# 25 tiles of 256 rows and 21 of 128 rows in place of 39 tiles of 256 rows for the expert products of a macaron block, with half sequence and row in one table word

### What is the reference?

```python
def ffn(x, router_w, router_b, w1, b1, w2, b2):          # x: 4 x 1024 x 128
    topk_val, topk_idx = jax.lax.top_k(x @ router_w.T + router_b, 2)
    weights = jax.nn.softmax(topk_val)
    def expert(xf, wa, ba, wb, bb):                        # wa: 1024 x 128, wb: 128 x 512
        h1, h2 = jnp.split(xf @ wa.T + ba, 2, axis=-1)
        return (jax.nn.silu(h1) * h2) @ wb.T + bb
    ...  # each token: the sum of its two experts' outputs, weighted

x = x + 0.5 * ffn(layernorm(x))
x = x + recurrence(layernorm(x))
x = x + 0.5 * ffn(layernorm(x))
```

### What was edited?

NTILE is 46: the first 25 tiles (NFULL) have 256 rows, the others 128. The table counts in units of 128 rows, and the last rows of each expert are listed in single units. For the first 25 tiles the half sequence and the row are one table word that SyncE takes apart in registers; for the others all half sequences are awaited once. Padding blocks are 128 rows, and one goes with every other load. The instructions of a tile take 128 or 256 columns. The diff, cut to its core:

```diff
@@ -18,7 +18,9 @@
 NE, HID, TOPK = 8, 512, 2
 HB = HID // P
 SLOT = 256
-NTILE = TOPK * TOK // SLOT + NE - 1
+NFULL = (TOPK * TOK - NE * (SLOT - 1) + SLOT - 1) // SLOT
+NUNIT = TOPK * TOK // P + NE - 1
+NTILE = NFULL + NUNIT - 2 * NFULL
 REG = TOK + SLOT
 ROWW = P + 2
 WS = 16.0
...
@@ -51,6 +54,7 @@
 NOWHERE = HALVES * AT_HALF + NE * NE * REG + NE - 1
 ALL_SENT = (TOPK * GT * (BATCH - 2) - AHEAD_2 - 1) // 2
 LATE_SENT = max(BURSTS)
+ROWS_UP = AT_HALF // NE
 HALF = SEQ // 2
 CHUNK = 4
 NC = SEQ // CHUNK
...
@@ -363,6 +365,14 @@
             if not (isinstance(value, int) and value <= 0):
                 eng.wait_ge(semaphore, value)
+        def rows_in(t):
+            return SLOT if t < NFULL else P
+        def sent_y(f, t):
+            each = lambda n: sum(16 * rows_in(u) // P for u in range(t % OUTS, n, OUTS))
+            return f * each(NTILE) + each(t)
         def expert_tiles(f, tile):
...
@@ -416,38 +426,44 @@
                 def pad(e):
                     row0 = sp.value_load(pad_i[0:1, f, e:e + 1], min_val=0, max_val=NE * REG - SLOT)
-                    sp.dma_start(rows_dram[f][bass.ds(row0, SLOT), :].rearrange("(p r) w -> p r w", r=2),
-                                 padrow[:, :, :]).then_inc(s_pad, 16)
+                    sp.dma_start(rows_dram[f][bass.ds(row0, P), :], padrow[:, :]).then_inc(s_pad, 16)
                 def pad_end():
-                    sp.dma_start(rows_dram[f][NE * REG:NE * REG + SLOT, :].rearrange("(p r) w -> p r w", r=2),
-                                 padrow[:, :, :]).then_inc(s_pad, 16)
+                    sp.dma_start(rows_dram[f][NE * REG:NE * REG + P, :], padrow[:, :]).then_inc(s_pad, 16)
                 def load(t, n, dma):
                     if f > 0 and t == KNOWN:
                         sp.wait_ge(s_tab, 3)
-                    row0 = sp.value_load(toff_i[0:1, f, t:t + 1], min_val=0, max_val=NE * REG)
-                    halves = sp.value_load(half_i[0:1, f, t:t + 1], min_val=1, max_val=HALVES)
-                    sp.wait_ge(s_rows[f], halves)
-                    if t == FIRST_OF[HALVES - 1]:
+                    if t < NFULL:
+                        found = sp.value_load(toff_i[0:1, f, t:t + 1], min_val=ROWS_UP, max_val=HALVES * ROWS_UP + NE * REG)
+                        row0 = sp.snap(nc.s_assert_within(found & (ROWS_UP - 1), 0, NE * REG))
+                        sp.wait_ge(s_rows[f], sp.snap(found >> (ROWS_UP.bit_length() - 1), min_val=1, max_val=HALVES))
+                    else:
+                        row0 = sp.value_load(toff_i[0:1, f, t:t + 1], min_val=0, max_val=NE * REG)
+                    if t == NFULL:
+                        sp.wait_ge(s_rows[f], HALVES)
                         sp.wait_ge(s_pad, 16 * (NE + 1) * (f + 1))
                     wait(sp, s_up[HB - 1], n(1 - STEP))
-                    sp.dma_start_transpose(xt_t[:, t % STEP, :, :], halves_dram[f][bass.ds(row0, SLOT), 0:2 * P])\
+                    sp.dma_start_transpose(xt_t[:, t % STEP, :, 0:rows_in(t)],
+                                           halves_dram[f][bass.ds(row0, rows_in(t)), 0:2 * P])\
                         .then_inc(s_xt[t % STEP], 16)
-                    wait(sp, s_ysent[t % OUTS], 32 * sent_before(f, t + OUTS - METAS, OUTS))
-                    sp.dma_start(meta[:, t % METAS, :, :],
-                                 rows_dram[f][bass.ds(row0, SLOT), P:].rearrange("(r p) w -> p r w", p=P))\
+                    if f > 0 or t >= METAS:
+                        used = t - METAS if t >= METAS else NTILE - METAS + t
+                        at = f if t >= METAS else f - 1
+                        sp.wait_ge(s_ysent[used % OUTS], sent_y(at, used) + 16 * rows_in(used) // P)
+                    sp.dma_start(meta[:, t % METAS, 0:rows_in(t) // P, :],
+                                 rows_dram[f][bass.ds(row0, rows_in(t)), P:].rearrange("(r p) w -> p r w", p=P))\
                         .then_inc(s_meta[t % STEP], 16)
-                    if f > 0 and t == KNOWN - NE:
+                    first_pad = STEP + 1 if f == 0 else KNOWN - NE
+                    if t == KNOWN - NE and f > 0:
                         sp.wait_ge(s_ends, 1)
-                    first_pad = STEP if f == 0 else KNOWN - NE
-                    if first_pad <= t < first_pad + NE:
-                        pad(t - first_pad)
+                    if t in range(first_pad, first_pad + 2 * NE, 2):
+                        pad((t - first_pad) // 2)
                     if t == STEP:
                         pad_end()
                     if f > 0 and t == RANKED + 2:
...
@@ -540,7 +556,7 @@
             def landed(f, t):
-                pool.wait_ge(s_ysent[t % OUTS], 32 * (sent_before(f, t, OUTS) + 1))
+                pool.wait_ge(s_ysent[t % OUTS], sent_y(f, t) + 16 * rows_in(t) // P)
                 pool.sem_inc(s_landed, 1)
             for f in range(2):
...
@@ -673,16 +689,16 @@
                 if half == 0:
                     wait(act_e, s_down, n(1 - BUFS))
-                nc.scalar.copy(acth[:, t % BUFS, 2 * half:2 * half + 2, :],
-                               act[:, 2 * half:2 * half + 2, :]).then_inc(s_acth[half], 1)
+                nc.scalar.copy(acth[:, t % BUFS, 2 * half:2 * half + 2, 0:rows_in(t)],
+                               act[:, 2 * half:2 * half + 2, 0:rows_in(t)]).then_inc(s_acth[half], 1)
             def weighted(f, t, n, dma):
                 act_e.wait_ge(s_meta[t % STEP], dma(STEP, 16))
-                wait(act_e, s_ysent[t % OUTS], 32 * sent_before(f, t, OUTS))
+                wait(act_e, s_ysent[t % OUTS], sent_y(f, t))
                 act_e.wait_ge(s_down, n(1))
-                for r in range(2):
+                for r in range(rows_in(t) // P):
                     ins = nc.scalar.mul(yout[:, t % OUTS, r, :], y_ps[t % 2][:, r * P:(r + 1) * P],
                                         meta[:, t % METAS, r, 1:2])
                 ins.then_inc(s_yout, 1)
...
@@ -925,27 +941,35 @@
                 dve.wait_ge(s_cnt, n + 1)
                 halves, segs = 2 * seqs, 2 * seqs * NE
-                ends = segs + (1 if seqs == BATCH else 0)
                 counts = count_bank(n)[:, 0:segs].rearrange("p (g e) -> p g e", e=NE)
                 numbers = count_i[:, 0:halves, :]
-                yield from linked(V.tensor_tensor(numbers, counts, round_up[:, 0:halves, :], ALU.add))
+                ins = V.tensor_copy(numbers, counts)
                 if seqs == BATCH:
                     V.tensor_scalar(needed_i[:, :, :], counts.rearrange("p (g c) e -> p c g e", c=2)[:, 1, 0:LATE, :],
-                                    float(SLOT - 1), None, ALU.add)
-                yield from linked(V.tensor_scalar(numbers, numbers, SLOT.bit_length() - 1, None, ALU.logical_shift_right))
-                yield from linked(V.tensor_copy(whole[:, 1:halves + 1, :], numbers))
+                                    float(P - 1), None, ALU.add)
+                    ins = V.tensor_scalar(count_i[:, HALVES, :], counts[:, HALVES - 1, :], float(P - 1), None, ALU.add)
+                yield from linked(ins)
+                ins = V.tensor_scalar(numbers, numbers, SLOT.bit_length() - 1, 1, ALU.logical_shift_right,
+                                      ALU.logical_shift_left)
+                if seqs == BATCH:
+                    ins = V.tensor_scalar(count_i[:, HALVES, :], count_i[:, HALVES, :], P.bit_length() - 1, None,
+                                          ALU.logical_shift_right)
+                    halves, segs = HALVES + 1, NSEG
+                yield from linked(ins)
+                ends = segs + (1 if seqs == BATCH else 0)
+                yield from linked(V.tensor_copy(whole[:, 1:halves + 1, :], count_i[:, 0:halves, :]))
                 flat = whole[:, :, :].rearrange("p g e -> p (g e)")
                 yield from linked(V.tensor_tensor(fresh[:, 0:segs], flat[:, NE:NE + segs], flat[:, 0:segs], ALU.subtract))
                 yield from linked(V.tensor_tensor_scan(first[:, 1:segs + 1], ones32[:, 0:segs], fresh[:, 0:segs], 0.0,
                                                        ALU.mult, ALU.add))
                 yield from linked(V.tensor_tensor(behind[:, 0:segs], flat[:, 0:segs], first[:, 0:segs], ALU.subtract))
-                yield from linked(V.scalar_tensor_tensor(shift_of[:, 1:ends + 1], behind[:, 0:ends], float(NE * SLOT),
+                yield from linked(V.scalar_tensor_tensor(shift_of[:, 1:ends + 1], behind[:, 0:ends], float(NE * P),
                                                          place[:, 0:ends], ALU.mult, ALU.add))
                 yield from linked(V.tensor_tensor(step_of[:, 0:ends], shift_of[:, 1:ends + 1], shift_of[:, 0:ends],
                                                   ALU.subtract))
                 if n == 0:
                     V.tensor_tensor(pad_i[:, 0, :], counts[:, HALVES - 1, :], rev_f[:, NE:2 * NE], ALU.add)
```

(95 more changed lines are left out.)

### What did one profiled run look like?

One profiled execution on the slowest core, in us unless ns is written; L12 is line 12 of the kernel. 1 busy time (PEld: TensorE's weight loads), 2 busy tenths in 40 slices (PEclk: granted clock), 3 DMA queues, 4 the chain that ended last, 5 costly groups with the idle time before them and its releaser, 6 DMA issues.

```text
span 513.4 us, 15691 instructions
## 1 busy us (share of the span) xinstructions
PE 445.0 (87%) x4586; PEld 393.4 (77%) x4586; DVE 427.7 (83%) x1404; ACT 344.3 (67%) x786; POOL 305.1 (59%) x307
## 2 busy tenths in 40 slices
PE   6782699999999999999889893999999999999930
PEld 2771499789999999976888892798877899999920
DVE  8988999789999997769998898589986677777771
ACT  4896178778888888856063541977677788888820
POOL 1077878777777777650002777777677775454560
PEclk9555599999999999999989996999999999999975
DMA  7961544344333343172001222452345343233166
GB/s 267 384 205 42 120 102 105 99 103 96 81 80 88 86 62 74 37 249 86 1 15 38 91 82 80 99 130 60 98 104 106 87 82 81 48 66 64 49 225 245
DMA packets 91230, 54.12 MB, mean 105 GB/s; under 512 B 70876, under 2 KB 81902, under 8 KB 91152
## 3 DMA queue, kind: packets, MB, share of 16 engines
q1 hardware_dynamic: 82064, 36.18, 28.0%
q0 software_dynamic: 9088, 16.94, 11.5%
HBM read 17.25 MB, written 23.24 MB: 79 GB/s over the span
## 4 chain that ended last, share of the span: by engine, by line
PE 48%; DVE 20%; SPq 14%; issue 7%; DMA 5%; ACT 4%; POOL 1%; DVEq 0%; ACTq 0%; POOLq 0%
PE bank L1489 9%; PE bank L1491 9%; PE bank L1490 9%; SPq L438 5%; PE bank L1511 4%; PE bank L1512 4%; PE bank L1513 4%; PE bank L1345 2%; SPq L431 2%; SPq L430 2%; DVE bn L817 2%; DVE xres L1131 2%; DVE wst L1247 2%; SPq L442 2%; PE bank L1460 2%
## 5 line engine op out<-in xcount | busy, mean ns | idle before, releaser
L535 POOL DMA_INDIRECT y<-yout,meta x156 | 165.4, 1061 | 84.3 <-issue 33.1
L518 POOL DMA_INDIRECT rows<-rows,slot_i x128 | 137.6, 1075 | 110.8 <-DVE slot_i L918 71.6
L1247 DVE SCALAR_TENSOR_TENSOR wst<-bank,bias,wst 128x256 f32<-128x256 f32 x312 | 149.4, 481 | 47.7 <-ACT wst L668 45.6
L1489 PE MATMUL bank<-xt_t,w1h 128*128 128x256 f16 x624 | 172.7, 277 | 13.3 <-DMA xt_t<-rows 11.4
L668 ACT ACTIVATE wst<-bank,bias 128x256 f32<-128x256 f32 x312 | 145.8, 473 | 54.0 <-PE bank L1491 45.4
L1490 PE MATMUL bank<-xt_t,w1h 128*128 128x256 f16 x624 | 172.5, 276 | 0.0
L1491 PE MATMUL bank<-xt_t,w1l 128*128 128x256 f16 x624 | 172.4, 276 | 0.0
L1511 PE MATMUL bank<-w2h,wst 128*128 x624 | 121.6, 219 | 0.2
L1513 PE MATMUL bank<-w2h,wst 128*128 x624 | 120.1, 219 | 0.0
L1512 PE MATMUL bank<-w2l,wst 128*128 x624 | 120.0, 219 | 0.0
L1253 DVE TENSOR_TENSOR wst<-wst 128x512 f16<-128x512 f32 x156 | 107.9, 692 | 3.8 <-ACT wst L676 3.6
(11 more groups left out here) (235 smaller groups left out, 479.6 us busy)
## 6 DMA issues: line engine op xcount, KB each, us to landing
rows<-rows SPq DMA_DIRECT2D x16, 256.0 KB, 4.0
yin<-y SPq DMA_DIRECT2D x8, 512.0 KB, 5.6
wst<-in_w_t SPq DMA_DIRECT2D x6, 512.0 KB, 8.8
y<-yout,meta POOLq DMA_INDIRECT x156
rows<-padrow SPq DMA_DIRECT2D x18, 130.0 KB
xres<-in_x SPq DMA_DIRECT2D x8, 256.0 KB, 5.0
yin<-in_w_t SPq DMA_DIRECT2D x4, 512.0 KB, 6.6
rows<-rows,slot_i POOLq DMA_INDIRECT x128, 2.3
```

Source lines behind the costliest of these rows:

```text
L518: pool.indirect_dma_start(out=rows_dram[f], out_offset=bass.IndirectOffsetOnAxis(ap=slot_i[:, k, f, g, t:t + 1], axis=0), in_=rows[:, k, g ...
L535: pool.indirect_dma_start(out=y_dram[f], out_offset=bass.IndirectOffsetOnAxis(ap=meta_i[:, t % METAS, r, 0:1], axis=0), in_=yout[:, t % OU ...
L1247: V.scalar_tensor_tensor(act[:, j, :], up_bank(f, t, j)[:, SLOT:], bias[:, HB + j, t:t + 1], gate[:, j, :], ALU.add, ALU.mult).then_inc(s_ ...
L1489: T.matmul(o, w1h[:, bass.ds(at, P)], xt_t[:, t % STEP, 0, :], start=True, stop=False)
```

### How long did it take before?

| what | value |
|---|---|
| median of 3 runs | 515.3 us (511.77 to 516.63) |
| profiled execution | 515.16 us, span 513.4 us |
| TensorE matmul busy | 445.0 us, 87% of the span, 4586 instructions |
| VectorE busy | 427.7 us, 83%, 1404 instructions |
| ScalarE busy | 344.3 us, 67%, 786 instructions |
| GpSimd busy | 305.1 us, 59%, 307 instructions |
| chain that ended last, by engine | PE 48%, VectorE 20%, SyncE's queue 14% |

### Did it help?

Change in run time: +6.6%.

| what | before | after |
|---|---|---|
| median | 514.71 us | 547.34 us (547.23 to 551.32, 4 runs) |
| ratio of after to before | | 1.066, 95% interval 1.061 to 1.071 |
| span of the profiled execution | 513.4 us | 545.6 us |

What follows compares the result with a forecast made beforehand. The prediction took TensorE to bound the 256-row tiles and ScalarE with VectorE the 128-row ones. Savings of 7 us for two phases, 3 and 1 us for DMA issue and 3 us for tails made 14 us: 501 us, range 488 to 513.

Steps and rivals of the forecast that it cites:

- A small tile is 2.0 us on TensorE and 2.55 us on ScalarE and VectorE: 128-row tiles of both expert phases: TensorE streams half the columns in 2.0 us; ScalarE and VectorE need an estimated 2.55 us.
- ScalarE and VectorE bind at 2.55 us: 128-row tiles: fixed instruction costs and waits between ScalarE and VectorE, no longer hidden by TensorE, set 2.55 us a tile.
- allowance for their hand-over: 128-row tiles: ScalarE and VectorE waiting for each other raises about 2.3 us a tile to 2.55 us.
- The saving of 3.5 us a phase: Each expert phase: 158 us before, 155 us after with 25 large and 21 small tiles; 7 us for two phases.
- The DMA issue gives 3 us in the second phase and 1 us in the first: Loads of the expert phases: a packed table word removes one register load, paddings go with every other tile; 3 and 1 us.
- Tails are 3 us shorter: Ends of the phases: the last tile sends one block in place of two, saving 3 us.
- The way to a slower end: Small tiles: TensorE idle a fifth of the time, loads and ScalarE-VectorE hand-over at 3.2 us a tile, about 521 us in all.

### Why was the prediction wrong?

The main cause of the 33 us: a 128-row tile is bound by TensorE's instruction stream, not by its columns and not by ScalarE. It takes 3.71 us against 4.07 us for a tile of twice the rows. With the experts of the small tiles made constants, the same matmuls with the same weight loads took 2.06 us a tile as long as TensorE could run ahead of ScalarE and VectorE, and the kernel 508.3 us in place of 547.3.

Point by point:

- *A small tile is 2.0 us on TensorE and 2.55 us on ScalarE and VectorE.* This is the step that failed. The 2.0 us counted streamed columns. It left out that every group of matmuls takes its weight address from the tile's expert in a register, 13 groups in a tile of either size, and that each tile loads that register. With two groups of the 13 made constant, the tile fell from 3.71 to 3.25 us, 0.23 us a group. Thirteen at that price, an estimate from two, are 3.0 us; the register load adds about 0.4 us by the gaps in the timeline. That is 3.4 of 3.71 us, and no run splits up the rest. Before, the same work lay under the 4.07 us of columns: constants in large tiles left them at 4.07 us. One tile of 4.07 us became two of 3.71 us. The 42 small tiles came (3.71 - 2.55) x 42 = 49 us dearer than predicted; 501 and 49 are 550, against 547 measured.
- *ScalarE and VectorE bind at 2.55 us.* The durations were right (367 and 395 ns against 363 and 388 ns). The limit exists, but it lies under that of the instruction stream: with constants the two took 2.32 us a tile where nothing else held them, close to the 2.3 us that the prediction had before its allowance for their hand-over. That the 21 small tiles of a phase took 2.55 us each in the mean, in both phases, is luck: in the second phase TensorE waited for loads, and in the first for VectorE (3.1 us from 164 to 188 us), which until 183 us also made the tables of the recurrence.
- *The saving of 3.5 us a phase.* Its own terms give less: 14 tiles of 4.05 us are 56.7 us, 21 of 2.55 us are 53.5 us, so 3.2 us. This is small beside the 49 us.
- *The DMA issue gives 3 us in the second phase and 1 us in the first.* The mechanism was right: from 384 to 406 us loads with a padding write followed at 4.1 to 4.5 us after the change and those without at 2.9 to 3.0 us, where before each had one and took 4.4 to 5.3 us (361 to 380 us). The packed word and the fewer paddings were not run apart. From the first bias matmul of a phase to the seventeenth it took 3.6 us less in the second (74.97 to 71.33 us) and 3.3 us less in the first (68.49 to 65.20 us). The first phase gave 1.9 us of it back at tile 21: its load waited 11.1 us for the last sequence's rows, which GpSimd finished writing no earlier than before (its last row instruction starts at 146.7 us, at 145.4 us before), and one tile took 5.98 us.
- *Tails are 3 us shorter.* From the last bias matmul to the end of the span it is 4.1 us less (23.4 to 19.3 us), and from the first phase's last to the second's first 1.7 us more (107.6 to 109.3 us): 2.4 us together.
- *The way to a slower end.* The direction was named with 3.2 us a tile, but from loads and the hand-over. In the small tiles after the change SyncE waited for TensorE before a load (16.6 us from 455 to 520 us), not the other way. Nor does 3.2 us give the 521 us that was named: 0.65 us more for each of 42 tiles on top of 501 are 528 us.

The prediction took for granted that TensorE's stream can feed a tile of half the columns. In the trace before, the stream runs ahead of 256 columns, and its work appears in no wait and no busy time. But asked for the lines of the first product's matmuls and of the expert's load, the profile before lists it (one large tile, 440.4 to 444.5 us; ns, least, median and most):

```profile
L1471 PEldq TENSOR_LOAD <-tex_i x1: 310/310/310, 444.0 to 444.0; - x1
L1489 PEldq FUSED_REGOPS  x8: 46/46/46, 440.7 to 443.8; - x8
L1491 PEldq ALU_OP  x8: 32/32/32, 440.8 to 443.9; - x8
```

These durations show that the work is there, not its price: they and those of the second product add up to 1.3 us a tile, less than the 3.4 us above.

The Trainium skill, "TensorE: Matmul & The Clock Gate", section "Wait — 56ns, not 53.3ns?", gives 55.6 ns from start to start for 128 columns at the full clock, and 62 ns for a matmul where the sequencer's code handles it, as a bound for short matmuls. The run with constants agrees with the first (0.055 us) and shows no sign of the second.

### What carries over to other kernels?

When a tile is halved, ask what in it doesn't halve on each engine, and count the instructions of the bounding engine that the busy time leaves out: register loads, address arithmetic, one set for each tile however few rows it has. A busy share of 9 tenths on TensorE is no proof that columns bind; the spacing of starts, and the word "issue" in the waits, tell. The register instructions can be counted before the change, by asking the profile for the lines of the matmuls. If small tiles are wanted, let consecutive ones share an expert's addresses, or make the expert a constant of the program; and look at once for the next limit, here ScalarE with VectorE at 2.32 us and the load at 2.5 us and more: with the experts of the small tiles made constants, 21 small tiles still took 53.5 us where 14 large ones took 53.7 us.

### What did the runs show of the hardware that was not expected?

- Computing the weight addresses of one group of three matmuls from a register cost TensorE's stream 0.23 us, more than the 0.17 us that the three 128-column matmuls take to stream. In the 256-row tiles it was hidden: 4.07 us with and without it.
- Loading the expert's register took 0.30 us on TensorE's queue and put the next matmul off by about 0.36 us. Addresses kept in registers cost nothing: with one register for all small tiles the matmuls started every 0.055 us.
- The transposing load was as dear to issue for 128 rows as for 256: 1.20 us and 1.22 us, medians from 460 to 520 and from 100 to 160 us after the change. With the small load of the rows' places and weights behind it, 0.43 us, one load took SyncE 2.5 us at the least. With the experts constant TensorE could take one every 2.06 us, and waited 6.8 us for loads from 450 to 488 us.
- TensorE's granted clock stayed at 1.00, the 2.4 GHz level, through 460 to 520 us after, with matmuls starting only every 0.1 us in the mean.
